# The second phase of a state-space-attention and top-1 MoE kernel, written out, with the layer norm taken in groups of four tiles

### What is the reference?

```python
# x: (4, 1024, 256) float32; eight experts, w_gate and w_up (8, 128, 256), w_down (8, 256, 128)
x = layernorm(x + attn(x))                      # first phase: a scan over time, projections
logits = x @ gate_w.T                           # second phase, from here on
sel = argmax(logits); rw = sigmoid(max(logits))
out = 0
for e in range(8):
    xs = x * (rw * (sel == e))[:, None]
    out = out + (xs @ w_up[e].T) * silu(xs @ w_gate[e].T) @ w_down[e].T
x = layernorm(x + out)                          # (v - mean) / sqrt(var + 1e-5)
```

### What was edited?

The second phase is written out step by step for all 39 tiles, and every wait is on a constant. The ring of loaded rows grows from 8 to 12, that of unnormalised tiles from 4 to 8; that of output tiles shrinks from 8 to 4. The variance's epsilon, the power, the negated mean and the copy of the token numbers are done once for four tiles (the last group has three). The normalised tile and its scatter come nine steps behind the gate product (before six and seven). VectorE's order within a step and GpSimd's (the group's power ahead of the scatter) are rearranged. The diff, cut; what is left out rewrites waits and indices in the same manner:

```diff
-    R1, R2 = 2, 8
-    R3 = 4
-
-    RES_LAG, STD_LAG, LN_LAG, OUT_LAG = 4, 5, 6, 7
+    R1 = 2
+    RF, RX, RO, RT = 12, 8, 4, 4
+    GROUP = 4
+    GROUPS = -(-ST // GROUP)
+
+    RES_LAG, NMR_LAG, OUT_LAG = 4, 5, 9
 
     ctx = ExitStack()
     with ctx:
...
 
-        fr = sb("fr", [P, R2, ROW])
-        fxt = sb("fxt", [P, R3, KC, P])
+        fr = sb("fr", [P, RF, ROW])
+        fxt = sb("fxt", [P, RT, KC, P])
         silu_g, hid = sb("silu_g", [P, 2, F]), sb("hid", [P, 2, F])
         hidt = sb("hidt", [P, 2, P])
-        x2p = sb("x2p", [P, R3, D])
-        fst, fmv, fve, frs, fnm = sb("fst", [P, R3, 6]), sb("fmv", [P, R3, 2]), sb("fve", [P, R3]), sb("frs", [P, R3]), sb("fnm", [P, R3])
-        token = sb("token", [P, R2], i32)
-        fout = sb("fout", [P, R2, D])
+        x2p = sb("x2p", [P, RX, D])
+        fst, fmv = sb("fst", [P, 2, 6]), sb("fmv", [P, 2, GROUP, 2])
+        fve, frs, fnm = sb("fve", [P, 2, GROUP]), sb("frs", [P, 2, GROUP]), sb("fnm", [P, 2, GROUP])
+        token = sb("token", [P, 2, GROUP], i32)
+        fout = sb("fout", [P, RO, D])
 
         ps = ctx.enter_context(nc.psum_tensor("ps", [P, 8, 512], fp32))
 
...
-        LOOP2 = (R2 + OUT_LAG, R2 + OUT_LAG + (ST - 1 - R2 - OUT_LAG) // R2 * R2)
+
+        def group(n):
+
+            return n // GROUP, n // GROUP % 2, n % GROUP, n % GROUP == GROUP - 1 or n == ST - 1
+
+        def stored_before(engine, n):
+
+            if n >= RO:
+                engine.wait_ge(out_stored[n % RO], 16 * (n // RO))
...
-                wait(sp, x2p_ready, j.n + 1 - R2)
-                wait(sp, tok_ready, j.n + 1 - R2)
-                sp.dma_start(fr[:, j.slot, :], sorted_rows.rearrange("(t p) r -> t p r", p=P)[bass.ds(at, 1), :, :].rearrange("t p r -> p (t r)"))\
-                  .then_inc(fr_loaded[j.slot], 16)
-
+                if n >= RF:
+                    sp.wait_ge(x2p_ready, n - RF + 1)
+                    sp.wait_ge(tok_ready, (n - RF) // GROUP + 1)
+                sp.dma_start(fr[:, n % RF, :], sorted_rows.rearrange("(t p) r -> t p r", p=P)[bass.ds(at, 1), :, :].rearrange("t p r -> p (t r)"))\
+                  .then_inc(fr_loaded[n % RF], 16)
...
-                if old.within(0, ST):
-                    r = old.c % R3
-                    act.wait_ge(fnm_ready, old.n + 1)
-                    wait(act, out_stored[old.slot], 16 * old.round)
-                    act.activation(fout[:, old.slot, :], x2p[:, r, :], ACT.Identity, bias=fnm[:, r:r + 1],
-                                   scale=frs[:, r:r + 1]).then_inc(fout_ready, 1)
-
-            run_steps(act, ffn_step, -1, *LOOP2, ST + LN_LAG, R2)
+                if 0 <= old < ST:
+                    g, half, i, _ = group(old)
+                    act.wait_ge(fnm_ready, g + 1)
+                    stored_before(act, old)
+                    act.activation(fout[:, old % RO, :], x2p[:, old % RX, :], ACT.Identity, bias=fnm[:, half, i:i + 1],
+                                   scale=frs[:, half, i:i + 1]).then_inc(fout_ready, 1)
+
+            for t in range(-1, ST + OUT_LAG):
+                ffn_step(t)
...
-                std, old = t.plus(-STD_LAG), t.plus(-OUT_LAG)
-                if old.within(0, ST):
-                    pool.wait_ge(fout_ready, old.n + 1)
-                    pool.wait_ge(tok_ready, old.n + 1)
-                if std.within(0, ST):
-                    r = std.c % R3
-                    pool.wait_ge(fve_ready, std.n + 1)
-                    wait(pool, fout_ready, std.n + 1 - R3)
-                    pool.tensor_tensor(frs[:, r:r + 1], fve[:, r:r + 1], minus_half[:, 0:1], ALU.pow).then_inc(frs_ready, 1)
-                if old.within(0, ST):
-
-                    pool.indirect_dma_start(out[:, :], bass.IndirectOffsetOnAxis(token[:, old.slot:old.slot + 1], axis=0),
-                                            fout[:, old.slot, :], None, bounds_check=TOK - 1, oob_is_err=False)\
-                        .then_inc(out_stored[old.slot], 16)
-
-            run_steps(pool, ffn_step, STD_LAG, *LOOP2, ST + OUT_LAG, R2)
+                std, old = t - NMR_LAG, t - OUT_LAG
+                if 0 <= std < ST and group(std)[3]:
+                    g, half, i, _ = group(std)
+                    pool.wait_ge(fve_ready, g + 1)
+                    if g >= 2:
+                        pool.wait_ge(fout_ready, (g - 1) * GROUP)
+                    pool.tensor_tensor(frs[:, half, 0:i + 1], fve[:, half, 0:i + 1], minus_half[:, 0:i + 1], ALU.pow).then_inc(frs_ready, 1)
+                if 0 <= old < ST:
+                    g, half, i, _ = group(old)
+                    pool.wait_ge(fout_ready, old + 1)
+                    pool.wait_ge(tok_ready, g + 1)
+                    pool.indirect_dma_start(out[:, :], bass.IndirectOffsetOnAxis(token[:, half, i:i + 1], axis=0),
+                                            fout[:, old % RO, :], None, bounds_check=TOK - 1, oob_is_err=False)\
+                        .then_inc(out_stored[old % RO], 16)
+
+            for t in range(NMR_LAG, ST + OUT_LAG):
+                ffn_step(t)
...
-                cur, res, old = t, t.plus(-RES_LAG), t.plus(-LN_LAG)
-                if res.within(0, ST):
-                    r = res.c % R3
-                    dve.wait_ge(y_ready, res.n + 1)
-                    wait(dve, fout_ready, res.n + 1 - R3)
-                    dve.tensor_tensor(x2p[:, r, :], ps[:, 6 + res.c % 2, 0:D], fr[:, res.slot, 0:D], ALU.add).then_inc(x2p_ready, 1)
-                    wait(dve, out_stored[res.slot], 16 * res.round)
-                    dve.tensor_copy(token[:, res.slot:res.slot + 1], fr[:, res.slot, token_col:token_col + 1].bitcast(i32)).then_inc(tok_ready, 1)
-                    dve.wait_ge(x2p_ready, res.n + 1)
-                    dve.bn_stats(fst[:, r, :], x2p[:, r, :]).then_inc(fst_ready, 1)
-                if old.within(0, ST):
-                    r = old.c % R3
-                    dve.wait_ge(frs_ready, old.n + 1)
-                    wait(dve, fout_ready, old.n + 1 - R3)
-                    dve.scalar_tensor_tensor(fnm[:, r:r + 1], fmv[:, r, 0:1], -1.0, frs[:, r:r + 1], ALU.mult, ALU.mult)\
+                cur, res, std = t, t - RES_LAG, t - NMR_LAG
+                if 0 <= res < ST:
+                    dve.wait_ge(y_ready, res + 1)
+                    if res >= RX:
+                        dve.wait_ge(fout_ready, res - RX + 1)
+                    dve.tensor_tensor(x2p[:, res % RX, :], ps[:, 6 + res % 2, 0:D], fr[:, res % RF, 0:D], ALU.add).then_inc(x2p_ready, 1)
+                if 0 <= cur < ST:
+                    dve.wait_ge(silu_ready, cur + 1)
+                    if cur >= 2:
+                        dve.wait_ge(hidt_ready, cur - 1)
+                    dve.scalar_tensor_tensor(hid[:, cur % 2, :], ps[:, cur % 2, F:2 * F], fr[:, cur % RF, D:D + 1],
+                                             silu_g[:, cur % 2, :], ALU.mult, ALU.mult).then_inc(hid_ready, 1)
+                if 0 <= std < ST and group(std)[3]:
+                    g, half, i, _ = group(std)
+                    dve.wait_ge(frs_ready, g + 1)
+                    if g >= 2:
+                        dve.wait_ge(fout_ready, (g - 1) * GROUP)
+                    dve.scalar_tensor_tensor(fnm[:, half, 0:i + 1], fmv[:, half, 0:i + 1, 0], -1.0, frs[:, half, 0:i + 1], ALU.mult, ALU.mult)\
                        .then_inc(fnm_ready, 1)
-                if res.within(0, ST):
-                    dve.wait_ge(fst_ready, res.n + 1)
-                if cur.within(0, ST):
-                    dve.wait_ge(silu_ready, cur.n + 1)
-                    wait(dve, hidt_ready, cur.n - 1)
-
-                    dve.scalar_tensor_tensor(hid[:, cur.c % 2, :], ps[:, cur.c % 2, F:2 * F], fr[:, cur.slot, D:D + 1],
-                                             silu_g[:, cur.c % 2, :], ALU.mult, ALU.mult).then_inc(hid_ready, 1)
-                if res.within(0, ST):
-                    r = res.c % R3
-                    dve.bn_aggr(fmv[:, r, :], fst[:, r, :]).then_inc(fmv_ready, 1)
-                    dve.wait_ge(fmv_ready, res.n + 1)
-                    dve.tensor_scalar(fve[:, r:r + 1], fmv[:, r, 1:2], EPS, None, ALU.add).then_inc(fve_ready, 1)
-
-            run_steps(dve, ffn_step, 0, *LOOP2, ST + LN_LAG, R2)
+                if 0 <= res < ST:
+                    g, half, i, last = group(res)
+                    dve.wait_ge(x2p_ready, res + 1)
+                    dve.bn_stats(fst[:, res % 2, :], x2p[:, res % RX, :]).then_inc(fst_ready, 1)
+                    if last:
+                        if g >= 2:
+                            for r in range(GROUP):
+                                dve.wait_ge(out_stored[r], 16 * (g - 1))
+                        first = g * GROUP % RF
+                        dve.tensor_copy(token[:, half, 0:i + 1], fr[:, first:first + i + 1, token_col].bitcast(i32)).then_inc(tok_ready, 1)
+                    dve.wait_ge(fst_ready, res + 1)
+                    if g >= 2:
+                        dve.wait_ge(fnm_ready, g - 1)
```

(148 more changed lines are left out.)

### What does the profiler show before the change?

One profiled execution on the slowest core, in us unless ns is written; L12 is line 12 of the kernel. 1 busy time (PEld: TensorE's weight loads), 2 busy tenths in 40 slices (PEclk: granted clock), 3 DMA queues, 4 the chain that ended last, 5 costly groups with the idle time before them and its releaser, 6 DMA issues.

```text
span 209.6 us, 4337 instructions
## 1 busy us (share of the span) xinstructions
PE 150.7 (72%) x896; PEld 132.8 (63%) x897; DVE 151.0 (72%) x623; ACT 121.0 (58%) x367; POOL 139.6 (67%) x184
## 2 busy tenths in 40 slices
PE   3699998878968887833220599999999999993000
PEld 3699997878957787821220578887786886871000
DVE  4956589999799999976764015888688798787300
ACT  2015786869668695962442045788586787774310
POOL 4470037377888888868777101588888888898860
PEclk9959999999999999975555589999999999999555
DMA  6984208262909190212238351345354544412210
GB/s 206 276 315 175 103 3 275 63 215 61 316 18 321 44 317 35 77 50 76 101 110 243 100 142 42 101 137 152 99 151 135 148 130 136 136 68 75 72 36 0
DMA packets 19258, 27.57 MB, mean 132 GB/s; under 512 B 2975, under 2 KB 15137, under 8 KB 19236
## 3 DMA queue, kind: packets, MB, share of 16 engines
q1 hardware_dynamic: 14416, 17.78, 28.2%
q0 software_dynamic: 3408, 8.43, 11.3%
q10 hardware_dynamic: 1412, 1.13, 1.9%
HBM read 17.71 MB, written 10.53 MB: 135 GB/s over the span
## 4 chain that ended last, share of the span: by engine, by line
PE 36%; POOL 29%; issue 18%; DVE 9%; DMA 3%; POOLq 1%; ACT 1%; SPq 0%; DVEq 0%
PE ps L959 13%; POOL sorted_rows L435 12%; PE ps L842 7%; PE ps L952 7%; POOL xbo L410 6%; PE ps L941 4%; POOL rstd L407 4%; POOL out L454 3%; POOL frs L451 2%; DMA fr<-sorted_rows 2%; PE ps L947 2%; DVE wz_lo L502 1%; PE ps L818 1%; DMA sorted_rows<-rows,dest 1%; POOL lg L398 1%
## 5 line engine op out<-in xcount | busy, mean ns | idle before, releaser
L454 POOL DMA_INDIRECT out<-fout,token x39 | 40.3, 1033 | 7.4 <-issue 6.0
L959 PE MATMUL ps<-w_gu,fxt 128*128 x156 | 40.6, 383 | 0.0
L435 POOL DMA_INDIRECT sorted_rows<-rows,dest x32 | 33.8, 1057 | 9.3 <-issue 9.3
L451 POOL TENSOR_TENSOR frs<-fve,minus_half 128x1 f32<-128x1 f32 x39 | 22.6, 580 | 17.0 <-DVE fve L809 16.0
L959 PEld LDWEIGHTS ps<-w_gu,fxt 128*128 128x128 f32 x156 | 29.6, 192 | 4.3 <-issue 0.3
L803 DVE SCALAR_TENSOR_TENSOR hid<-ps,fr,silu_g 128x128 f32<-128x128 f32 x39 | 13.7, 351 | 21.9 <-ACT silu_g L330 16.3
L336 ACT ACTIVATE fout<-x2p,fnm,frs 128x256 f32<-128x256 f32 x39 | 23.3, 598 | 7.6 <-DVE fnm L795 7.5
L952 PE MATMUL ps<-w_dn,hidt 128*128 x78 | 24.6, 398 | 1.5 <-ACT hidt L326 0.9
L330 ACT ACTIVATE silu_g<-ps,fr 128x128 f32<-128x128 f32 x39 | 14.3, 367 | 18.0 <-PE ps L959 18.0
L410 POOL TENSOR_TENSOR xbo<-xr,bo_row 128x512 f32<-128x512 f32 x14 | 18.6, 1335 | 3.1 <-DMA xr<-in_x 3.1
L321 ACT ACTIVATE fxt<-ps 128x256 f32<-128x256 f32 x39 | 14.4, 368 | 8.8 <-PE ps L941 8.8
(11 more groups left out here) (144 smaller groups left out, 406.5 us busy)
## 6 DMA issues: line engine op xcount, KB each, us to landing
fr<-sorted_rows SPq DMA_DIRECT2D x39, 129.0 KB, 2.1
xts<-in_xt SPq DMA_DIRECT2D x8, 512.0 KB, 5.3
xr<-in_x SPq DMA_DIRECT2D x8, 512.0 KB, 4.2
w_gu<-in_wgu SPq DMA_DIRECT2D x8, 256.0 KB, 4.5
w_dn<-in_wdn SPq DMA_DIRECT2D x8, 128.0 KB, 4.7
sorted_rows<-empty_row ACTq DMA_DIRECT2D x5, 129.0 KB, 4.1
out<-fout,token POOLq DMA_INDIRECT x39, 2.6
sorted_rows<-empty_row SPq DMA_DIRECT2D x4, 129.0 KB, 3.5
```

The lines of the kernel that those rows point to most:

```text
L435: pool.indirect_dma_start(sorted_rows[:, :], bass.IndirectOffsetOnAxis(dest[:, p2.slot, b:b + 1], axis=0), rows[:, p2.slot, b, :], None).t ...
L451: pool.tensor_tensor(frs[:, r:r + 1], fve[:, r:r + 1], minus_half[:, 0:1], ALU.pow).then_inc(frs_ready, 1)
L454: pool.indirect_dma_start(out[:, :], bass.IndirectOffsetOnAxis(token[:, old.slot:old.slot + 1], axis=0), fout[:, old.slot, :], None, bound ...
L959: mm = pe.matmul(ps[:, h, 0:2 * F], fxt[:, cur.c % R3, kc, :], w_gu[:, bass.ds(e_cur, 1), kc, :].rearrange("p a n -> p (a n)"), start=(kc ...
```

### How fast was the old version?

| what | value |
|---|---|
| time, median of 3 runs | 213.29 us |
| the three runs | 213.29, 212.01, 214.75 us |
| span of the profiled execution (its own time is not listed) | 209.6 us |
| mean granted TensorE clock in it | 0.874 of full speed |
| TensorE matmul busy | 150.7 us (72%) |
| VectorE busy | 151.0 us (72%) |
| ScalarE busy | 121.0 us (58%) |
| GpSimd busy | 139.6 us (67%) |

### Did it help?

The edit cost 4.9% of the run time.

The changed kernel takes 222.78 us (median of 4 runs, 220.19 to 223.41), the kernel before 213.16 us (212.01 to 214.75): a ratio of 1.049, 95% interval 1.0421 to 1.0559. It is slower. The profiled execution of the changed kernel has a span of 220.8 us against 209.6, at the same mean granted clock of 0.874.

The account below looks back on a forecast made before the run. TensorE was to bound the phase until about 184.0 us, then GpSimd's queue: last scatter at 197.2 us instead of 202.53, 5.3 us earlier, less 0.3 given back, so 5.0 us gained and 208.3 us predicted, range 204.5 to 212.5.

Parts of the forecast that it names:

- GpSimd set the pace in the second half: Second phase before the change: one scatter and one power per tile on GpSimd, 1.83 us apart, stall TensorE.
- 35 steps of 1.62 us: TensorE as the limit after the change, from tile 3's gate product to tile 38's, ending at about 184.0 us.
- what is given back: At each group's end VectorE waits for GpSimd's power and delays the residual freeing TensorE's bank; 0.3 us net allowed.
- The allowance of 0.75 us: GpSimd's added time per group for the power between scatters, on top of 1.28 us between directly following scatters.
- The final queue: GpSimd's end after the last gate product: eight scatters and the last group's power, last scatter starting at 197.2 us.
- the power of tiles 32 to 35: GpSimd's power behind the last product's SiLU, hidden tile and group work: takes 0.58 us, ready at 187.4 us.
- The way to the other side: Rival: each of ten groups stalls TensorE for a scatter and power, 1.62 us, giving 224 us; slower: chance 0.06.
- the 5 us that was forecast: Net gain for the whole kernel: last scatter 5.3 us earlier, less 0.3 us given back.

### Why was the prediction wrong?

The main cause of the slower time: VectorE, whose program runs in order, waits once in four tiles for GpSimd's power at a place ahead of the next residual add, and that add frees the PSUM bank that TensorE's next down product but one writes. The second cause is the same chain: the statistics, moved behind the hidden tile, also stand ahead of the next residual add. Together they made four of TensorE's steps (gate product to gate product) 8.2 us long, with one step of 2.9 us, where four unhindered ones take 6.5. In the changed kernel, with VectorE's negated mean, which waits for the power, moved one step later and behind the residual add, four steps took 7.2 us and the kernel 215.02 us instead of 222.78. With the statistics alone put back ahead of the hidden tile, four steps took 7.8 us and the kernel 218.42 us. With both of these edits four steps took mostly 6.7 us and the kernel 211.50 us, a ratio of 0.9959 (0.9919 to 0.9999) to the kernel before, where the change as it stood had 1.049. The written-out code, the constant waits, the rings and the grouping are all still in that kernel, so as a whole they do not make it slower than before; what each of them costs or gains was not run.

Point by point:

- That GpSimd set the pace in the second half, with one scatter and one power in 1.83 us a tile, fits: from tile 14 to tile 38 TensorE's mean step before was 1.80 us, and with VectorE's order mended its mean step over tiles 3 to 38 is 1.68 us against 1.75 before.
- That TensorE would then run 35 steps of 1.62 us failed (as a sum, 127.09 + 35 x 1.62 is 183.8 us, not the 184.0 that was forecast). They took 2.00 us each in the mean, 35 x 0.38 = 13.3 us more. The step of the argument that failed is the one sentence on what is given back: the prediction saw that VectorE would wait for a power behind a running scatter and hold up the residual that frees the bank, and allowed 0.3 us net for the whole phase, without any working. Measured by groups of four steps against 6.5 us, the wait alone (statistics put back) cost 1.3 us, the order of the statistics alone (negated mean later) 0.6 us, both together 1.7 us a group. It had read the mechanism and not sized it: the residual add had no slack, since in the traces the down product starts some 0.25 us after that add's end (163.78 and 164.02 us in the changed kernel).
- The moved statistics were put at nothing. With the negated mean already taken later, putting them first as well took the kernel from 215.02 to 211.50 us.
- The allowance of 0.75 us for what a group's power adds between scatters was too small: on four columns the power took 1.05 us, not 0.58. With the power taken of one column only, the changed kernel took 218.43 us, 4.35 us less. A longer power costs in the wait of each group and again in the final queue on GpSimd.
- The final queue, reckoned at 13.2 us from the last gate product to the last scatter, took 15.1 us. With the power of one column it took 14.4 us, so about 0.7 us of the excess is the longer power. Most of the rest is in the trace: the power of tiles 32 to 35, reckoned to start 2.8 us after the last gate product, started 3.9 us after its SiLU. Its variances were ready at 201.22 us, but it stood behind a scatter in GpSimd's program:

```profile
201.53 0.97 POOL L467 DMA_INDIRECT out<-fout,token  x1 [0.30 <-issue]
202.51 1.06 POOL L462 TENSOR_TENSOR frs<-fve,minus_half 128x4 f32<-128x4 f32 x1
203.76 1.04 POOL L467 DMA_INDIRECT out<-fout,token  x1 [0.19 <-issue]
```

- These add up: 1.5 us by which this execution's phase began later, 13.3 us of steps and 1.9 us of queue make 16.7 us, and the last scatter started at 213.70 us where 197.2 was forecast, 16.5 us later; the 0.2 us between the two is the slip in the sum above.
- The way to the other side, a stall of a whole scatter and power (1.62 us) in each of ten groups with a time of 224 us, was given a chance of 0.06. The measured 222.78 us is close to it, in part by luck: a group lost about 1.7 us, but VectorE's wait for the power was only 1.1 us long, and the rest came from the place of the statistics, which that rival did not name.
- Even with both edits the kernel gains 0.4% (1 us), not the 5 us that was forecast. There the mean step is 1.68 us instead of 1.62 (2.2 us over 35 steps), one step of 2.90 us among them, where VectorE waits for a scatter's landing; and the queue is 15.3 us instead of 13.2. As that queue forms, four scatters and one power take GpSimd 6.2 us (from the scatter at 185.35 us to that at 191.57), 1.56 us a tile, so it is nearly as slow as TensorE and enters the end with scatters waiting. Whether this kernel would reach the forecast with a shorter power was not run.

The profile's releaser misled in one place. It said that TensorE's down product waited for ScalarE's copy of the hidden tile; with the statistics put back ahead of the hidden tile the product started 0.11 us ahead of that copy and 0.26 us after the residual add's end. The Trainium skill, page "Perfetto Trace Analysis", section "Optimization Strategy", reads a gap that repeats on the engine that should be saturated as a possible sign of too few SBUF or PSUM buffers. This case agrees in part: the gap of 1 us every four steps is a wait for one of two banks, and two edits to the order of VectorE's program, with no bank added, brought the mean step from 2.00 to 1.68 us.

### What carries over to other kernels?

Before work is grouped, find for each engine's program the instruction on which the busiest engine depends, and see what stands ahead of it in order: a wait that is new there can cost nearly its full length on the busiest engine, as here, however idle the waiting engine is on average (VectorE was busy for 65% of the changed kernel's span). Put the consumer of a slow engine's result one step later, behind that instruction, at a place where the program waits anyway. Price a grouped operation at its grouped width from a row of like width, and not by the narrow one.

### What did the runs show of the hardware that was not expected?

GpSimd's power on 128 partitions takes 0.58 us for one column, 0.89 us for three and 1.05 us for four: about 0.16 us for each column more, on top of some 0.42 us. The three columns are the last group's, in the changed kernel:

```profile
207.46 0.89 POOL L462 TENSOR_TENSOR frs<-fve,minus_half 128x3 f32<-128x3 f32 x1
```

Grouping four tiles' powers saved 4 x 0.58 - 1.05 = 1.27 us of GpSimd in four tiles, and made the one that others wait for nearly twice as long. The Trainium skill, page "GPSIMD Engine Reference", section "Elementwise — side-by-side cycle accounting", gives about 2.6 cycles per element and core for a two-input elementwise operation, measured on an addition (4497 ns for 2048 elements). By an estimate from that figure three more columns would add less than 0.01 us. The power, which is not an addition, took 0.47 us more (1.05 less 0.58), and the measurement decides.
